# Down's chunks in eight places, x's batch ahead of late weights, and sums of the first pair by halves

**Profiler page.** How to read it: one execution, slowest core, us unless ns; L and a number is a source line. 1 busy time by engine, 2 the same in 40 slices (tenths; PEclk the granted TensorE clock), 3 DMA queues, 4 the chain that set the end, 5 groups by cost and what they waited for, 6 DMA issues and landing times.

```text
span 1236.2 us, 15589 instructions
## 1 busy us (share of the span) xinstructions
PE 1182.7 (96%) x5700; PEld 991.4 (80%) x5700; DVE 925.0 (75%) x1499; ACT 524.6 (42%) x954; POOL 191.9 (16%) x205
## 2 busy tenths in 40 slices
PE   2899999999899999999999999999999999999998
PEld 2878888778788878887888788878887888888886
DVE  7875776664898899838777995687779938777876
ACT  7522222233545446444334552633435525343443
POOL 0131437100000017200000370000006400000000
PEclk9999999999999999999999999999999999999999
DMA  8659878763366679512333794133349631333663
GB/s 290 208 165 306 267 243 275 238 224 123 112 235 221 227 261 337 194 62 77 103 94 106 242 310 160 35 103 94 91 133 317 229 109 59 95 88 99 207 235 130
DMA packets 120112, 219.41 MB, mean 177 GB/s; under 512 B 11234, under 2 KB 61538, under 8 KB 114276
## 3 DMA queue, kind: packets, MB, share of 16 engines
q1 hardware_dynamic: 114660, 210.02, 51.5%
q0 software_dynamic: 5376, 8.40, 2.1%
HBM read 172.08 MB, written 46.30 MB: 177 GB/s over the span
## 4 chain that ended last, share of the span: by engine, by line
PE 79%; DVE 13%; DMA 3%; ACT 3%; issue 2%; SPq 1%; DVEq 0%; ACTq 0%
PE bank_d L1598 19%; PE bank_c L1598 18%; PE bank_a L1598 17%; PE bank_b L1598 10%; PE ps_base L1598 7%; PE ps_conv L1598 3%; DVE z_r L1032 2%; PE ps_ag L1643 1%; ACT z_r L735 1%; DMA xa<-in_x_t 1%; PE ps_scale L1605 1%; DVE w_r L1032 1%; DMA down_scratch<-dstage 1%; DVE act_r L1032 1%; DMA w_r<-gate_up_scratch 1%
## 5 line engine op out<-in xcount | busy, mean ns | idle before, releaser
L1598 PE MATMUL bank_c<-z_r,w_r 128*128 128x512 f32 x672 | 162.2, 390 | 4.5 <-DVE u L1499 4.5
L1598 PE MATMUL bank_d<-z_r,w_r 128*128 128x512 f32 x672 | 161.5, 389 | 3.1 <-DVE u L1519 3.1
L1598 PE MATMUL bank_a<-z_r,w_r 128*128 128x512 f32 x672 | 161.5, 389 | 0.0
L1598 PEld LDWEIGHTS bank_c<-z_r,w_r 128*128 128x128 f32 x672 | 125.6, 188 | 33.1 <-issue 7.3
L1598 PEld LDWEIGHTS bank_d<-z_r,w_r 128*128 128x128 f32 x672 | 126.1, 188 | 29.6 <-issue 3.5
L693 POOL DMA_INDIRECT low_raw<-in_lora_a,ia_u x96 | 96.8, 1008 | 331.0 <-DVE bg_r L1032 302.6
L1598 PEld LDWEIGHTS bank_a<-z_r,w_r 128*128 128x128 f32 x672 | 125.9, 188 | 25.9
L1032 DVE TENSOR_TENSOR w_r<-w_r 128x512 fp32r<-128x512 f32 x196 | 131.0, 685 | 1.2 <-ACT w_r L735 1.1
L735 ACT ACTIVATE act_r<-act 128x512 fp32r<-128x512 f32 x140 | 88.2, 631 | 83.1 <-PE bank_c L1598 24.8
L735 ACT ACTIVATE w_r<-w_r 128x512 fp32r<-128x512 f32 x196 | 110.9, 620 | 5.7 <-DMA w_r<-gate_up_scratch 5.6
L1032 DVE TENSOR_TENSOR act_r<-act,act_r 128x512 fp32r<-128x512 f32 x140 | 97.4, 698 | 20.4 <-ACT act_r L735 20.0
(11 more groups left out here) (248 smaller groups left out, 1966.9 us busy)
## 6 DMA issues: line engine op xcount, KB each, us to landing
w_r<-gate_up_scratch SPq DMA_DIRECT2D x84, 512.0 KB, 3.8
wdn<-down_split_scratch SPq DMA_DIRECT2D x28, 1024.0 KB, 5.5
wdn<-down_split_scratch SPq DMA_DIRECT2D x28, 768.0 KB, 4.6
toep<-kernel_scratch SPq DMA_DIRECT2D x32, 512.0 KB, 4.3
xa<-in_x_t SPq DMA_DIRECT2D x8, 1024.0 KB, 9.6
x_scratch<-x1t SPq DMA_DIRECT2D x8, 1024.0 KB, 7.2
res<-x_scratch SPq DMA_DIRECT2D x8, 1024.0 KB, 5.6
out_x<-res SPq DMA_DIRECT2D x8, 1024.0 KB, 5.0
```

Of the source, the lines that this page charges most:

```text
L1598: last = pe.matmul(out, wk[a], xk[b], start=start and n == 0, stop=stop and n == total - 1, skip_group_check=more)
```

**Starting point.**

| what | value |
|---|---|
| time, median of 3 runs | 1239.7 us (1239.67 to 1240.81) |
| profiled execution, its own time | 1238.03 us |
| span of its profile | 1236.2 us |
| TensorE matmuls busy | 1182.7 us (96%) |
| VectorE busy | 925.0 us (75%) |
| ScalarE busy | 524.6 us (42%) |
| granted TensorE clock, mean | 0.994 of full speed |
| granted clock, 115 to 120 us and 235 to 240 us | 0.66 |
| twelve base matmuls of an ordinary slot | 2.75 to 2.92 us |
| last low part of down's weights in the first pair (from 335.40 us) | 1.23 us, and 0.79 us idle before it |
| hidden sum, T sum, low part on VectorE, each | 0.6 to 0.7 us |

**Task.**

```python
x = x + L0_ffn(L0_cond(x, ...))     # x: 128 samples, 32 heads, 512 features
x = x + L1_ffn(L1_cond(x, ...))
# L0_cond: causal convolution of each head with its own kernel of length 512, masked by length
# L0_ffn:  x @ W_base.T + b_base + gated mixture of 8 experts of rank 16
# L1_cond: x @ base_weight.T + bias + one of 32 adapters of rank 16 per sample
def _anemll_linear(x, w, su, sv):
    w_eff = w * (su @ sv)
    return jnp.einsum('bsh,oh->bso', x, w_eff)
a = _anemll_linear(x, gate_w, gate_su, gate_sv)       # 512 -> 1792
b = _anemll_linear(x, up_w, up_su, up_sv)             # 512 -> 1792
d = jax.nn.silu(a) * b
return _anemll_linear(d, down_w, down_su, down_sv)    # 1792 -> 512
```

**Modification.** Down's chunks get eight staging places in place of four (the four new ones lie where the first gate weights were), are loaded in slots 21, 21, 22, 22, 24, 27 and 28 and scaled from slot 22 on. In the sync engine's slot the stores, the down loads and x's batch now stand ahead of the kernels' stores and the late gate and up loads. In each group's first pair the two sums u2 and u3 are made by halves (gate half, then up half), and TensorE waits for each half by itself. In the first group's first pair, the last low part of the split down weights moves to the pair's end. In down the hidden sums of the last pair move from step 0 to step 4, the T1 sums from steps 0 to 6 to steps 2 to 8, and the adapter splits to steps 14, 27, 37 and 42.

```diff
--- before.py
+++ after.py
@@ -69,19 +69,22 @@
 
 
 GU_SLOTS = (2, 3, 5, 6, 7, 9, 10, 11, 13, 14, 15, 17, 18, 19)
-DN_SLOTS = (23, 25, 26, 27, 29, 30, 31)
+DN_SLOTS = (22, 23, 25, 26, 27, 29, 30)
+
+DN_LOADS = (21, 21, 22, 22, 24, 27, 28)
+DN_HOME = (0, 1, 2, 3, 4, 5, 6, 7, 0, 1, 4, 5, 6, 7)
 NGU = 2 * PAIRS
 
 XT_STEPS = (8, 9, 10, 11, 26, 30, 31, 33)
-AT_STEPS = (13, 21, 29, 37)
+AT_STEPS = (14, 27, 37, 42)
 BG_STEPS = (0, 1)
 
-T4_STEP = 12
+SUMS_STEP, T1_STEP, T4_STEP = 4, 2, 12
 R21_STEPS, R12_STEPS = (22, 24), (23, 25)
 R22_STEPS, C22_STEPS = (32, 34), (35, 36)
 C11_STEPS, C21_STEPS = (38, 39), (43, 44)
 
-AT_SLOTS = (25, 26, 28, 30)
+AT_SLOTS = (25, 26, 27, 29)
 
 
 ZORD = ((0, 0), (0, 1), (4, 0), (4, 1), (1, 0), (1, 1), (2, 0), (2, 1),
@@ -111,7 +114,7 @@
         gu = [place(n, [P, PAIRS, KD, 2 * P], F32, o) for n, o in (("gate_w", 0), ("up_w", 28672))]
         xa = place("xa", [P, XSLOTS, KD, HB, P], F32, 57344)
         comb = place("comb", [P, 2, 4, 2 * P], F32, 81920)
-        dstage = place("dstage", [P, 4, DIM], F32, 81920)
+        dstage = [place(f"dstage{n}", [P, 4, DIM], F32, o) for n, o in ((0, 0), (1, 81920))]
         base_r = place("base_r", [P, 2, KD, DIM], F32R, 90112)
         x1t = place("x1t", [P, 2, 8, KD, HB * HS], F32, 122880)
         hwt_r = place("hwt_r", [P, 2, HB * P], F32R, 139264)
@@ -250,8 +253,8 @@
         s_comb = sem("combinations_made")
         s_aout = sem("plain_blocks_out")
         s_sout = [sem(f"combinations{n}_out") for n in range(2)]
-        s_din = [sem(f"down_chunk{n}_in") for n in range(4)]
-        s_dout = [sem(f"down_chunk{n}_out") for n in range(4)]
+        s_din = [sem(f"down_chunk{n}_in") for n in range(8)]
+        s_dout = [sem(f"down_chunk{n}_out") for n in range(8)]
         s_proj = sem("proj_weights_in")
         s_b1 = sem("block1_constants_in")
         s_step = sem("s4_vector_step")
@@ -345,6 +348,7 @@
         s1_made = sem("first_product_copied")
         u2_made = sem("second_sum_made")
         u3_made = sem("third_sum_made")
+        gate_step = sem("first_pair_gate_sum_made")
         c22_made = sem("hidden22_made")
         c21_made = sem("hidden21_made")
         c12_made = sem("hidden12_made")
@@ -369,6 +373,9 @@
         def down_slot(s):
 
             return tuple(2 * DN_SLOTS.index(s) + n for n in range(2)) if s in DN_SLOTS else ()
+
+        def down_chunk(c):
+            return dstage[DN_HOME[c] // 4][:, DN_HOME[c] % 4]
 
         def head_of(v, j):
 
@@ -498,12 +505,12 @@
                 sp.dma_start(ws_d[pr, :, 6, m, :], comb[:, n % 2, 3, :]).then_inc(s_sout[n % 2], 16)
 
             def load_down(c):
-                wait(sp, s_dout[c % 4], 16 * (c // 4))
-                sp.dma_start(dstage[:, c % 4, :], t["down_wt"][c * P:(c + 1) * P, :]).then_inc(s_din[c % 4], 16)
+                wait(sp, s_dout[DN_HOME[c]], 16 * DN_HOME[:c].count(DN_HOME[c]))
+                sp.dma_start(down_chunk(c), t["down_wt"][c * P:(c + 1) * P, :]).then_inc(s_din[DN_HOME[c]], 16)
 
             def store_down(c):
                 sp.wait_ge(s_wmul, 2 * NGU + c + 1)
-                sp.dma_start(wd_d[c], dstage[:, c % 4, :]).then_inc(s_dout[c % 4], 16)
+                sp.dma_start(wd_d[c], down_chunk(c)).then_inc(s_dout[DN_HOME[c]], 16)
 
             def store_x1(b):
                 sp.wait_ge(x1_done, HB * (b + 1))
@@ -529,6 +536,25 @@
                     sp.wait_ge(s_tsp, 1)
                     load_x(2)
                     load_gate_up(FIRST_PAIRS - 1, (1,))
+                if s - 1 in GU_SLOTS:
+                    store_plain(GU_SLOTS.index(s - 1))
+                if s - 2 in GU_SLOTS:
+                    store_combinations(GU_SLOTS.index(s - 2))
+                for c in down_slot(s - 1):
+                    store_down(c)
+                if s == DN_LOADS[0]:
+                    sp.wait_ge(s_aout, 3 * 16 * NGU)
+                if s == DN_LOADS[2]:
+                    for n in range(2):
+                        sp.wait_ge(s_sout[n], 32 * PAIRS)
+                for n in range(CH // 2):
+                    if s == DN_LOADS[n]:
+                        load_down(2 * n)
+                        load_down(2 * n + 1)
+                if s >= 9 and s % HB == 1:
+                    store_x1((s - 9) // HB)
+                    if XSLOTS <= (s - 1) // HB + 1 < NB:
+                        load_x((s - 1) // HB + 1)
                 if s == K_SLOT + 1:
                     store_kernels(1)
                     sp.wait_ge(s_k, 2)
@@ -538,24 +564,6 @@
                         if pr == PAIRS - 1:
                             sp.wait_ge(s_kout, 80)
                         load_gate_up(pr)
-                if s - 1 in GU_SLOTS:
-                    store_plain(GU_SLOTS.index(s - 1))
-                if s - 2 in GU_SLOTS:
-                    store_combinations(GU_SLOTS.index(s - 2))
-                for c in down_slot(s - 1):
-                    store_down(c)
-                if s == DN_SLOTS[0] - 1:
-                    for n in range(2):
-                        sp.wait_ge(s_sout[n], 32 * PAIRS)
-                    for c in range(4):
-                        load_down(c)
-                for c in down_slot(s - 2):
-                    if c + 4 < CH:
-                        load_down(c + 4)
-                if s >= 9 and s % HB == 1:
-                    store_x1((s - 9) // HB)
-                    if XSLOTS <= (s - 1) // HB + 1 < NB:
-                        load_x((s - 1) // HB + 1)
                 if s == SEQ - 3:
                     sp.wait_ge(x1_done, HB * (NB - 2))
                     sp.dma_start(proj_raw[:], t["proj_wt"].rearrange("(k p) n -> p k n", p=P)).then_inc(s_proj, 16)
@@ -563,6 +571,8 @@
                     sp.wait_ge(s_aout, 3 * 16 * NGU)
                     for n in range(2):
                         sp.wait_ge(x1_out[n], 16 * (NB // 2 - 1))
+                    for n in range(4):
+                        sp.wait_ge(s_dout[n], 16 * DN_HOME.count(n))
                     load_xt(0, 0)
                 if s == SEQ:
                     load_xt(0, 1)
@@ -623,8 +633,8 @@
 
             for n in range(2):
                 sp.wait_ge(x1_out[n], 16 * (NB // 2))
-            for n in range(4):
-                sp.wait_ge(s_dout[n], 16 * (4 if n < 2 else 3))
+            for n in range(8):
+                sp.wait_ge(s_dout[n], 16 * DN_HOME.count(n))
             sp.wait_ge(xl_split, 2 * KD)
             for part in range(len(W_PARTS)):
                 load_tiles(0, 0, part)
@@ -1283,9 +1293,9 @@
                 dve.tensor_tensor(w, w, sc[kh][:].rearrange("p (k i) -> p k i", k=2), ALU.mult).then_inc(s_wmul, 1)
 
             def scale_down(c):
-                dve.wait_ge(s_din[c % 4], 16 * (c // 4 + 1))
+                dve.wait_ge(s_din[DN_HOME[c]], 16 * (DN_HOME[:c].count(DN_HOME[c]) + 1))
                 dve.wait_ge(s_wfull, 2 * NGU + c + 1)
-                dve.tensor_tensor(dstage[:, c % 4], dstage[:, c % 4], sc[c % 2][:], ALU.mult).then_inc(s_wmul, 1)
+                dve.tensor_tensor(down_chunk(c), down_chunk(c), sc[c % 2][:], ALU.mult).then_inc(s_wmul, 1)
 
             def at_low(g, u):
                 dve.wait_ge(at_hi, UNITS * g + u + 1)
@@ -1472,8 +1482,21 @@
                 dve.wait_ge(dw_step, 2 * p + 2)
                 dve.tensor_tensor(c4, a12, c2, ALU.subtract).then_inc(dw_made, 1)
                 low(dw_last[:, 1], a22, dw_last[:, 0]).then_inc(dw_split, 1)
+
+            def split_combined(p):
                 dve.wait_ge(dw_hi, p + 1)
                 low(dw_comb[:, :, 1], dw_comb[:, :, 1].bitcast(F32), dw_comb[:, :, 0]).then_inc(dw_split, 1)
+
+            def first_sums(g):
+
+                n = PAIRS * g
+                dve.tensor_tensor(u2[:, 0], s1[:, 0], BB[:, 0], ALU.add).then_inc(gate_step, 1)
+                dve.wait_ge(prod_done, 14 * n + 8)
+                dve.wait_ge(gate_step, 2 * g + 1)
+                dve.tensor_tensor(u3[:, 0], u2[:, 0], BC[:, 0], ALU.add).then_inc(gate_step, 1)
+                dve.tensor_tensor(u2[:, 1], s1[:, 1], BB[:, 1], ALU.add).then_inc(u2_made, 1)
+                dve.wait_ge(u2_made, n + 1)
+                dve.tensor_tensor(u3[:, 1], u2[:, 1], BC[:, 1], ALU.add).then_inc(u3_made, 1)
 
             def pair(g, p):
                 n = PAIRS * g + p
@@ -1484,19 +1507,23 @@
                     w_low(q + 4)
                 if g == 0 and p:
                     split_down_pair(p)
+                    split_combined(p)
                 dve.wait_ge(prod_done, 14 * n + 6)
                 dve.wait_ge(s1_made, n + 1)
                 if p == 0:
                     dve.wait_ge(z_split, 14 * (g + 1))
                 wait(dve, mul_done, 4 * n)
-                dve.tensor_tensor(u2[:], s1[:], BB[:], ALU.add).then_inc(u2_made, 1)
                 if p:
+                    dve.tensor_tensor(u2[:], s1[:], BB[:], ALU.add).then_inc(u2_made, 1)
                     w_low(q + 5)
+                else:
+                    first_sums(g)
                 if last:
```

(28 more changed lines are left out.)

**Estimate beforehand.** TensorE was taken to bound the kernel, busy 1182.7 of 1236.2 us. Gains of 4.5 (convolution stage, net) + 3 + 0.8 + 4.2, about 12.5 us off 1239.7, gave 1227.0 us, range 1221.5 to 1233.0.

**Outcome.** About level: a run takes 0.25% less time than it did.

The changed kernel took 1236.0 us (median of 20 runs, 1233.7 to 1239.2); the kernel before, measured again beside it, took 1239.2 us (20 runs). The ratio is 0.9975, 95% interval 0.9967 to 0.9984: faster by about 3 us, a quarter of the 12.5 that were forecast. One of its runs was profiled: it took 1236.69 us, and its span is 1234.9 us against 1236.2 before.

A forecast was written before the change was run, and what follows sets the result against it.

The forecast's parts named there:

- The moved low part: First group's first pair: moving the last low part only fills 0.79 us of idle before it; 0.8 us net gain.
- Chunks ahead of x's seventh batch: Convolution stage, slot 21: four chunks (1 MB) put the batch 2 to 4 us later, a new stop: 4 us back.
- Down chunks in eight places: Convolution stage: eight places and earlier loads end VectorE's 5.91 us wait for a chunk and TensorE's second stop: 4.8 us gained.
- x's batch ahead of late weights: Convolution stage, first x1 stop: x's batch goes ahead of kernel stores and two late weight loads; about 3.7 us gained.
- Half sums: Each group's first pair: sixth product starts after two half sums, not two whole ones; most of 4 x 0.76 = 3 us.
- Sums spread over down: Down's start: four waits, 4.3 us in all, fit behind three buffered steps once the work is spread out; 4.2 us gained.

**Why the prediction was wrong.**

The forecast was 1227.0 us with a range of 1221.5 to 1233.0, the measured time 1236.0. The direction was right, since the other gains were larger than the loss; the size was four times too large. The main cause is one move, that of the last low part of the first pair's down weights to the end of the pair: it makes the second pair of the first group wait for stores, 7.3 us on TensorE, and the twelve matmuls behind that stop take some 2.5 us more at the lower clock. The move alone, in the kernel before, took the time from 1239.0 to 1246.0 us; the changed kernel with only this move undone took 1229.7.

- **The moved low part: the step that failed.** The forecast said that the move only fills 0.79 us of idle on VectorE, "0.8 us net". It counted the moved instruction's own time and its neighbours on VectorE, and left out what waits for it elsewhere. Its end releases the five stores of the pair's split weights, and the next pair's split writes the buffers that these stores read. In the changed kernel the low part ended at 340.2 us, the last store was issued at 342.08 and landed at 347.0, and VectorE stood idle 5.67 us, with the sums for TensorE's sixth product behind it. What the move was meant for it did: made alone, it shortened the first pair's stop from 3.15 to 1.54 us. With the second pair's weights made in buffers of their own, in the same order of work, the stop was gone and the kernel took 1231.5 us. The Trainium skill (Trainium Kernel Development and Optimization, section Best Practices) advises two buffers so that transfers overlap with compute; that run agrees, with 5.67 us of wait taken away.
- **Chunks ahead of x's seventh batch: right, uneven in size.** Forecast: the batch 2 to 4 us later, and a new stop that gives 4 us back. The batch came 3.7 us later by its slot. TensorE stood 2.86 us and ran the next twelve matmuls in 4.55 us in place of 2.9, and its schedule slipped by 5.0 us between slots 22 and 25 (slot 22 began 1.85 us ahead of the kernel before, slot 25 3.1 us behind it). With the chunks loaded one slot later and nothing else changed the kernel took 1232.3 us in place of 1236.0, so the flaw costs about 4. It is no part of what the forecast missed. In two more profiles with this order of loads the stop was 1.98 us without the lower clock and 2.75 us with it.
- **Down chunks in eight places: right.** Forecast 4.8 us. The stop in slot 28 is in no profile with eight places; the schedule won 4.65 us between slots 25 and 29 (3.1 behind became 1.5 ahead).
- **x's batch ahead of late weights: right, uneven in size.** Forecast 3.7 us. In the profile of the change a stop of 0.77 us was left of 1.84, x was used from 112.02 us in place of 112.59, and TensorE's schedule gained 2.7 us there. In the four other profiles with this order it was used from 109.3 to 110.3 us and no stop is left there; in the one with the low part back in its place the gain was 3.7 us, as forecast. In another profile with the old order it was used from 113.11 and the stop was 3.39. The order was worth issuing about 1 to 2 us sooner; how long the transfer then takes varies by more than that, 8.7 to 11.2 us from issue to use.
- **Half sums: right for three groups of four, a loss in the other.** Forecast 3 us. The waits of 0.8 us are gone in groups 1 to 3. In group 0 the 0.76 us only bring TensorE sooner to the next stop, and the sum that ends this stop comes 0.6 us later in VectorE's queue than before: with the low part in its old place, the stop was 4.32 us instead of 3.15, the clock fell behind it, and two products on TensorE was 2.2 us behind the kernel before, counted from the start of the unit stage, in place of 0.76 ahead. No run has the half sums alone; this is read from the two profiles, whose program is otherwise the same there.
- **Sums spread over down: right.** Forecast 4.2 us; the waits at down's start fell from 4.3 us to 0.7, so 3.6. From down of group 1 to down of group 2 the time was 236.30 us before and 234.23 with the change, 2.1 us less, of which the wait of 1.10 at down's start and the one of 0.83 at the first pair make 1.9.

With the low part in its old place and the chunks one slot later the kernel took 1225.3 us against 1239.1: 13.8 us, of 15.7 forecast for the parts that are left. Most of the rest is what the first pair of group 0 lost by the half sums (1.8 us in that kernel's profile).

**What to carry to other kernels.**

Before an instruction is moved later, list who waits for its signal, not only what stands beside it on its engine: if a store follows and the next round writes what the store reads, the move costs the store's issue and landing (here 6.8 us from the end of the low part) wherever it exceeds the slack. When a place is freed so that something can be loaded earlier, look at which needed transfer now stands behind it: here 1 MB of chunks that could as well come one slot later delayed a batch whose slack was about half a microsecond. And where two engines run close to each other through a stretch, a small gain on one is often only a longer wait at the next meeting point.

**What the runs showed of the hardware.**

Whether the clock falls behind a stop can't be told from the length of that stop. Stops of 3.15, 2.00, 1.98 and 1.54 us were followed by twelve matmuls in 2.98 to 3.04 us, at the full 2.4 GHz (the granted clock was 1.00 in the 4 or 5 us around each); stops of 1.84, 1.94, 2.03 and 2.04 us by twelve in 4.54 to 4.62 us, part of them at 1.2 GHz (the granted clock was 0.66 of full in the 5 us around each). One more stop of 1.84 us, in the kernel before with the low part moved, was followed by twelve in 3.02 us. A stop near 2 us thus cost either 2 us or nearly 4. Of the three kernels with a 2.0 us stop at the same place, behind the first pair's sum, one kept the clock (the change itself) and two lost it (chunks one slot later, and the second set of buffers). The Trainium skill (TensorE: Matmul & The Clock Gate, section What's actually happening) says that the clock has two states, set by how busy the array has been of late; the two groups of durations here agree with two states.

The same 1 MB batch of x, issued behind the same transfers, came into use 8.7, 9.7, 10.1, 10.2 and 11.2 us after its issue in five profiles. A slack of half a microsecond at such a transfer is none.
